# Head and first step of a token, mixer and binary-FFN kernel: taps by a broadcast transfer, another load order, norms from mean and row scale

### Which function is being tuned?

```python
gray = einsum('bchw,c->bhw', x, (0.2989, 0.587, 0.114))
edge = abs(conv(gray, scharr)).sum(axis=1) / 2          # [8, 256, 256]
h = concatenate([edge, txt], axis=1)                    # [8, 333, 256]
h = h + attn(layernorm(h))       # attn: norm, 3-tap conv over tokens, gates, scan, x + out
h = h + ffn(layernorm(h))        # 512 -> 1024 -> 1024 -> 256, weights +-1, relu * 2
layernorm = lambda v: (v - mean(v)) / sqrt(var(v) + 1e-5)
```

### What was edited?

- The taps are loaded by one transfer that broadcasts them to 128 partitions; the product with ones and its pause in the warm-up go; the warm-up is nine zero products in a row.
- Image 0: green block 1 is loaded by SyncE's queue, fourth of five, and no longer by ScalarE's.
- Head: VectorE normalises with (value - mean) * scale, without the bias. The text tile keeps its bias.
- Second image: the text tile's second norm is made by VectorE behind its last low half, no longer by ScalarE; tile 1 is normalised by ScalarE after the last high half.
- First step: the third high half before the weight conversion, the normalisation before both edge starts, one edge update more ahead of the second norm's bias. In the head the seam of block 0 of image 1 comes after two more convolution products.

```diff
-        rows_one = sb("rows_one", [1, 18])
-        ones = sb("ones", [1, P])
+        rows_taps = sb("rows_taps", [P, 18])
...
-            sp.dma_start(rows_one[:], row_pack[0:18].unsqueeze(0)).then_inc(ld_row, 16)
-            for j in range(2):
-                for c in (0, 2):
-                    sp.dma_start(img[:, 0, c, j], x[0, c, j * P:(j + 1) * P]).then_inc(ld_block[c][j], 16)
+            sp.dma_start(rows_taps[:], row_pack[0:18].partition_broadcast(P)).then_inc(ld_row, 16)
+            for c, j in ((0, 0), (2, 0), (0, 1), (1, 1), (2, 1)):
+                sp.dma_start(img[:, 0, c, j], x[0, c, j * P:(j + 1) * P]).then_inc(ld_block[c][j], 16)
...
-                           bias=nmr2[:, t:t + 1]).then_inc(norm2_ok.sem, 1)
+                           bias=nmr2[:, t:t + 1]).then_inc(norm2_ok.sem, NT - 1 if t == tiles[-1] == 1 else 1)
...
                 h0_high(0, 1)
+                h0_high(0, 2)
                 w1_convert(6, 7)
-                h0_high(0, 2)
                 h0_high(0, 3)
                 w1_convert(7, NH)
-                edge_first(2, 0, 0, edge_init.sem, edge[0])
                 normalize(1, 1)
-                edge_first(2, 0, 1, edge_init.sem, edge[1])
+                for c in range(2):
+                    edge_first(2, 0, c, edge_init.sem, edge[c])
...
-                normalize2(1, 1, (0, 1))
+                normalize2(1, 1, (0,))
                 h1_high(0, 3)
+                normalize2(1, 1, (1,))
                 edge_fold(2)
-                normalize2(1, 1, (2,))
...
-            for j in range(2):
-                act.dma_start(img[:, 0, 1, j], x[0, 1, j * P:(j + 1) * P]).then_inc(ld_block[1][j], 16)
+            act.dma_start(img[:, 0, 1, 0], x[0, 1, 0:P]).then_inc(ld_block[1][0], 16)
...
-                dve.wait_ge(first_nmr, FIRST_TILES.index(t) + 1)
-                V.tensor_scalar(norm[:, t], h0[:, t], rs1[:, 1, t:t + 1], nmr[:, 0, 1, t:t + 1],
-                                ALU.mult, ALU.add).then_inc(first_norm, 1)
+                dve.wait_ge(first_rs, FIRST_TILES.index(t) + 1)
+                V.tensor_scalar(norm[:, t], h0[:, t], mom1[:, t, 0:1], rs1[:, 1, t:t + 1],
+                                ALU.subtract, ALU.mult).then_inc(first_norm, 1)
...
-                V.tensor_scalar(norm2[:, t], FIRST_OUT[t], rs2[:, t:t + 1], nmr2[:, t:t + 1],
-                                ALU.mult, ALU.add).then_inc(first_norm2, 1)
+                V.tensor_scalar(norm2[:, t], FIRST_OUT[t], mom2[:, t, 0:1], rs2[:, t:t + 1],
+                                ALU.subtract, ALU.mult).then_inc(first_norm2, 1)
+
+            def normalize2_text_second():
+                wait(dve, pow2, 1, 1)
+                V.tensor_scalar(norm2[:, 2], h1[:, 1, 2], mom2[:, 2, 0:1], rs2[:, 2:3],
+                                ALU.subtract, ALU.mult).then_inc(second_text, 1)
...
-                edges(2, 0, 12, 13)
+                edges(2, 0, 12, 14)
                 norm2_bias(1)
-                edges(2, 0, 13, 16)
+                edges(2, 0, 14, 16)
                 h1_low(0, 3)
+                normalize2_text_second()
...
-            dve.wait_ge(rows_psum, 1)
-            V.tensor_scalar(taps[:], Bk[:, 0, 0:18], 0.5, None, ALU.mult).then_inc(taps_set, 1)
+            dve.wait_ge(ld_row, 16)
+            V.tensor_scalar(taps[:], rows_taps[:], 0.5, None, ALU.mult).then_inc(taps_set, 1)
...
             tile_stats_first(1)
-            tile_bias_first(0)
             tile_moments_first(1)
             normalize_first(0)
             V.tensor_scalar(var1[:, 0], mom1[:, :, 1], EPS, None, ALU.add).then_inc(first_var, 1)
-            tile_bias_first(1)
             normalize_first(1)
...
             for t in range(2):
-                norm2_bias_first(t)
                 normalize2_first(t)
...
                     wait(pe, ready, n, t + 1)
+                    if t == 2 and text_ready:
+                        pe.wait_ge(text_ready, 1)
...
-            keep_busy(Q[1], 2)
-            pe.wait_ge(ones_set, 1)
-            pe.wait_ge(ld_row, 16)
-            mm(Bk[:, 0, 0:18], ones[:], rows_one[:], start=True, stop=True).then_inc(rows_psum, 1)
-            keep_busy(Q[1], 6)
+            keep_busy(Q[1], 9)
...
-            pe.wait_ge(seam_rows[1], 32)
-            conv_seam(1, 0, 0)
             for dx in range(1, 3):
                 conv_rows(1, 0, 1, dx)
-            conv_seam(1, 0, 1)
+            pe.wait_ge(seam_rows[1], 32)
+            for j in range(2):
+                conv_seam(1, 0, j)
```

More of the change, by code:

```diff
@@ L203, in early_fusion_kernel @@
         ld_row = sem("ld_row")
-        ones_set = sem("ones_set")
         calm_set = sem("calm_set")
-        rows_psum = sem("rows_psum")
         ld_rows = sem("ld_rows")
@@ L255, in early_fusion_kernel @@
         first_mix = sem("first_mix")
+        second_text = sem("second_text")
         first_norm = sem("first_norm")
@@ L414, in _ @@
             nc.gpsimd.memset(table_in[:], 0.0).then_inc(table_set, 1)
-            nc.gpsimd.memset(ones[:], 1.0).then_inc(ones_set, 1)
             nc.gpsimd.memset(identw[:], 0.0).then_inc(ident_set, 1)
@@ L942, in normalize2_first @@
                 k = FIRST_TILES.index(t)
-                dve.wait_ge(first_nmr2, k + 1)
+                dve.wait_ge(first_rs2, k + 1)
                 wait(dve, h1_ok, 0, k + 1)
-                V.tensor_scalar(norm2[:, t], FIRST_OUT[t], rs2[:, t:t + 1], nmr2[:, t:t + 1],
-                                ALU.mult, ALU.add).then_inc(first_norm2, 1)
+                V.tensor_scalar(norm2[:, t], FIRST_OUT[t], mom2[:, t, 0:1], rs2[:, t:t + 1],
[4 more added lines that the diff above has]
+                                ALU.subtract, ALU.mult).then_inc(second_text, 1)
             def w0_part(f, half):
@@ L1210, in end_token_first, with transposes @@
                 return last
-            def transposes(src, ready, n, done):
+            def transposes(src, ready, n, done, text_ready=None):
                 for t in range(NT):
                     wait(pe, ready, n, t + 1)
+                    if t == 2 and text_ready:
+                        pe.wait_ge(text_ready, 1)
                     transpose_tile(src, t, done if t == NT - 1 else None)
@@ L1436, in step @@
                     layer3_text(b, late)
-                    transposes(norm2, norm2_ok, n, pe_t2)
+                    transposes(norm2, norm2_ok, n, pe_t2, second_text if first else None)
                     layer3(b, (1,), early)
```

### What does the profiler show before the change?

One profiled execution on the slowest core, in us unless ns is written; L12 is line 12 of the kernel. 1 busy time (PEld: TensorE's weight loads), 2 busy tenths in 40 slices (PEclk: granted clock), 3 DMA queues, 4 the chain that ended last, 5 costly groups with the idle time before them and its releaser, 6 DMA issues.

```text
span 337.4 us, 6023 instructions
## 1 busy us (share of the span) xinstructions
PE 332.7 (99%) x2222; PEld 239.2 (71%) x2222; DVE 269.6 (80%) x596; ACT 154.9 (46%) x272; POOL 29.7 (9%) x49
## 2 busy tenths in 40 slices
PE   8999999999999999999999999999999999999996
PEld 7867676777577866787676866777666875777665
DVE  5798999989997999889997999979998875626122
ACT  4478856067504662258513663067522644034110
POOL 5301200030001100110001100101001100000000
PEclk9999999999999999999999999999999999999999
DMA  6940041003300122001400123001200000001001
GB/s 202 327 134 0 1 127 40 2 1 99 108 2 0 42 77 92 0 1 56 149 0 0 40 62 103 0 0 43 72 2 0 12 31 2 1 0 42 2 0 40
DMA packets 15660, 16.14 MB, mean 48 GB/s; under 512 B 2375, under 2 KB 13859, under 8 KB 15639
## 3 DMA queue, kind: packets, MB, share of 16 engines
q1 hardware_dynamic: 15257, 15.52, 14.6%
q10 hardware_dynamic: 382, 0.34, 0.3%
HBM read 9.96 MB, written 2.73 MB: 38 GB/s over the span
## 4 chain that ended last, share of the span: by engine, by line
PE 85%; issue 10%; DVE 3%; POOL 1%; ACT 0%; POOLq 0%; DVEq 0%
PE psQ L1310 21%; PE psQ L1311 21%; PE psQ L1368 7%; PE psB L1235 5%; PE psA L1235 5%; PE psB L1303 5%; PE psQ L1319 2%; PE psA L1200 2%; PE psQ L1379 2%; PE psQ L1224 2%; PE psB L1242 2%; PE psA L1293 2%; PE psB L1246 1%; PE psQ L1221 1%; PE psB L1310 1%
## 5 line engine op out<-in xcount | busy, mean ns | idle before, releaser
L1310 PE MATMUL psQ<-r0h,w 128*128 128x333 f16 x512 | 145.7, 304 | 0.1
L1311 PE MATMUL psQ<-r0l,w 128*128 128x333 f16 x512 | 145.7, 304 | 0.0
L541 ACT ACTIVATE r<-psQ 128x666 f16<-128x666 f32 x32 | 23.2, 724 | 104.7 <-PE psQ L1311 104.7
L1310 PEld LDWEIGHTS psQ<-r0h,w 128*128 128x128 f16 x512 | 49.5, 97 | 26.3 <-issue 3.7
L741 DVE SCALAR_TENSOR_TENSOR edge<-gray,taps,edge 128x512 f32<-128x512 f32 x96 | 67.1, 746 | 0.2
L1311 PEld LDWEIGHTS psQ<-r0l,w 128*128 128x128 f16 x512 | 49.5, 97 | 23.2
L961 DVE SCALAR_TENSOR_TENSOR r<-psQ,r 128x666 f16<-128x666 f32 x32 | 27.3, 853 | 30.6 <-ACT r L541 30.5
L1368 PE MATMUL psQ<-w,r 128*128 128x256 f16 x224 | 26.7, 272 | 0.0
L443 POOL TENSOR_TENSOR rs<-var,neg_half 128x3 f32<-128x3 f32 x7 | 8.6, 1234 | 186.0 <-DVE var L935 186.0
L1368 PEld LDWEIGHTS psQ<-w,r 128*128 128x128 f16 x224 | 21.6, 98 | 2.9
L541 ACT ACTIVATE r0h<-psQ 128x666 f16<-128x666 f32 x24 | 17.3, 725 | 10.0 <-PE psQ L1311 6.0
(11 more groups left out here) (172 smaller groups left out, 491.1 us busy)
## 6 DMA issues: line engine op xcount, KB each, us to landing
img<-in_x_dram SPq DMA_DIRECT2D x7, 768.0 KB, 5.0
gray<-gray SPq DMA_DIRECT2D x12, 225.8 KB
out_dram<-outb SPq DMA_DIRECT2D x7, 256.0 KB
k_raw<-in_L_ffn_k_dram SPq DMA_DIRECT2D x1, 1024.0 KB, 6.5
w_in<-in_w_pack_dram SPq DMA_DIRECT2D x1, 704.0 KB, 8.0
h<-in_txt_dram SPq DMA_DIRECT2D x8, 77.0 KB
out_dram<-outb SPq DMA_DIRECT2D x7, 77.0 KB
img<-in_x_dram SPq DMA_DIRECT2D x4, 128.0 KB, 3.0
```

Of the source, the lines that this page charges most:

```text
L541: act_fn(dst[:, 2 * q:2 * q + 2, 0:S], src[:, :, 0:S], ACT.Relu).then_inc(done.sem, 1)
L1310: mm(dst, lhs, high[:, k, 0:S], start=first, stop=False)
L1311: return mm(dst, lhs, low[:, k, 0:S], start=False, stop=last)
```

### What were the times without the change?

| | |
|---|---|
| time, median of 3 | 338.88 us (338.6 to 339.08) |
| profiled execution, its own time | 339.14 us |
| its span in the profile | 337.4 us |
| TensorE (PE) busy | 332.7 us, 99% |
| VectorE (DVE) busy | 269.6 us, 80% |
| ScalarE (ACT) busy | 154.9 us, 46% |
| GpSimd (POOL) busy | 29.7 us, 9% |
| granted TensorE clock | full in all 40 slices |
| one edge update of VectorE (128x512, 96 of them) | mean 746 ns |

### What did the forecast say?

TensorE, busy for 99% of the span, was taken to end the kernel. Savings of 0.2 (head), 0.3 (first norm), 0.2 and 0.3 (first step) made 1.0, from 338.9 to 337.9 us, range 337.1 to 338.7.

### Faster or slower?

Run time went up by 0.56%.

The changed kernel took 340.94 us (median of 5 runs, 340.21 to 341.08) against 338.92 us of the kernel before; the ratio is 1.0056 with a 95% interval of 1.0046 to 1.0067. It is 2.0 us slower. (Two executions of later experiments, of 699 and 1971 us, are left out of the ratios, and without them the medians would move by less than 0.1 us.)

A forecast was written before the change was run, and what follows sets the result against it.

The forecast's parts named there:

- The head: Start of kernel: one load issue fewer on ScalarE moves its table load about 0.4 us forward; 0.2 us counted.
- First norm: Head's first normalisation: without the bias between row scale and normalisation, TensorE's wait of 0.27 us shrinks; 0.3 us counted.
- First step: TensorE's pause at 41.18 us for the third low half (0.2 us), and its wait before the late text products (0.3).
- The named danger: Edge starts after normalisation make VectorE's edges and next mix up to 1 us late, TensorE waits: 339.4 us; slower 0.09.

### Why the prediction of 337.9 us was wrong

I had forecast 1.0 us less, as a sum of four savings in the first 71 us; the kernel got 2.0 us slower, 340.94 against 338.92.

**The main cause.** The broadcast transfer of the taps lands 3.06 us after its issue, where the single-partition load was there after 1.41 us at the latest. So the taps stand 1.02 us later, and with them the bands and the first grey block, which ScalarE and VectorE make behind the first band. The nine warm-up products run out at 5.2 us, and TensorE pauses for 0.95 us ahead of its first real product. TensorE had worked at half pace since its first zero product, and the pause puts off its full pace from 7.9 to 10.5 us. With the taps and the warm-up alone put back the kernel took 338.81 us; with them alone changed it took 340.73 us. With the late taps kept and three more zero products laid over the pause it took 339.59 us, and the kernel before, with three zero products taken out, took 340.19 us against 338.87: there the pause is 0.85 us and all else is on time. So of the 2.1 us between 340.94 and 338.81, the pause with its late full pace is 1.1 us by the ratios to the kernel before and 1.35 by the medians, and the lateness by itself is the rest, 0.8 to 0.9 (by the medians 339.59 - 338.81).

**The head: I counted -0.2, it was +1.75 us.** The prediction said that the load of ScalarE's function table moves 0.4 us forward, that "the broadcast taps must land in time", and that the warm-up stays about as long. The table load did move (by 0.46 us), and the order of the image blocks did no harm. The step that failed is the condition that I wrote down and didn't price: a transfer to 128 partitions was taken to land like one to a single partition. The rows on the page had a hint: `rows_all`, by the same broadcast, took 5.8 us to landing, beside much traffic. The length of the warm-up was the second thing I had taken as fixed: it ended near 5.4 before and at 5.2 now, while the grey block that it had to reach moved to 6.1.

**What a pause costs.** I had counted waits of TensorE at their length. Here the first real product comes 0.75 us later, and the ten convolutions behind it take 1.0 us more, 6.71 us against 5.71, because the full pace comes later. In the kernel before, with three zero products taken out, the first real product came 0.22 us earlier, and the time still grew by 1.1 to 1.3 us: there the cost is the pace alone. In the run with only the taps and the warm-up changed the granted clock was 0.51, that is 1.2 GHz, from 8.6 to 11.9 us, after a stretch in which TensorE was busy for half the time. The Trainium skill, "TensorE: Matmul & The Clock Gate", Part 1, says that the array runs at half clock when it has been idle and gets the full clock only after sustained work; three traces agree, with the half pace lasting to 10.5 us where the pause is, to 7.9 us in the kernel before, and to 6.8 us with twelve warm-up products. One is otherwise: with only the taps and the warm-up changed, TensorE came out of 1.49 us of idleness at full pace (loads of 0.19 us from 6.7 us on) and fell to half pace at 8.7 us, while it was at work. So the runs show what the pause costs, and not by what rule the clock changes.

**The broadcast.** With every image load held back until the taps were there, they still needed 2.6 us. So most of the extra time comes with the 128 packets of 72 bytes, the smaller part with the traffic beside them. With only the taps and the warm-up changed, where ScalarE's queue still carries two image loads, the broadcast took 3.59 us; beside the same loads the single packet of the kernel before took at most 1.41. The Trainium skill, "DMA: Bandwidth & Descriptors", section "Why small descriptors are slow (HBM only)", says that each packet bears a fixed overhead; this trace agrees in direction, 2.6 us for 128 packets against at most 1.41 for one; how much of the 1.2 us is overhead of the packets no run shows.

**First norm: I counted -0.3, it was -0.23, less 0.16 given back.** Normalising from mean and scale took the bias out of the chain, and the last tile's transpose gained 0.23 us against the seam product. But both seam products of the next image now stand behind the two convolutions, and the residual product waits for ScalarE behind them; the first projection starts 1.68 us later than before where the transpose started 1.52 us later. I had seen the moved seam and given it no price.

```profile
20.71 0.30 PEld L1270 LDWEIGHTS psQ<-res,identw 128*128 128x128 f32 x2 [0.44 <-ACT edge_abs L483]
```

**First step: I counted -0.5, the pauses went, and it came back.** The pause near 41 us shrank by 0.27 us (the distance to the kernel before fell from 1.68 to 1.41), and the pause of 0.3 us ahead of the late text products vanished, as forecast. Six us later a new wait stands in the list of TensorE's waits of the changed kernel:

```profile
PE psQ L1310 <- DVE outb L978: 0.4, 1, 0.4
```

The next products reuse the accumulators that VectorE's output pass must read first, and that pass starts 8.13 us after GpSimd's scale where it started 7.76 us after it. TensorE had been 0.45 us ahead and lost 0.71. The step that failed: I took a removed pause of the engine that is 99% busy as time won at the end, while VectorE, about 80% busy, was what it waited for at the next meeting. This is the timeline there, of GpSimd, VectorE and TensorE, in the changed kernel and then in the kernel before:

```profile
68.47 1.28 POOL L439 TENSOR_TENSOR rs<-var,neg_half 128x3 f32<-128x3 f32 x1 [26.04 <-DVE var L930]
...
71.99 0.41 DVE L945 TENSOR_SCALAR norm<-h,mom,rs 128x256 f32<-128x256 f32 x1
...
72.75 0.69 DVE L764 TENSOR_TENSOR h<-edge_abs 128x512 f32<-128x512 f32 x1 [0.35 <-ACT edge_abs L477]
...
73.16 2.35 PE L1368 MATMUL psQ<-w,r 128*128 128x256 f16 x20
...
74.35 0.30 DVE L973 TENSOR_TENSOR textT<-psQ,textL 128x154 f32<-128x154 f32 x1
...
74.95 0.32 DVE L771 BATCH_NORM_AGGREGATE mom<-st 128x2 f32<-128x6 f32 x3 [0.30 <-issue]
...
76.60 0.75 DVE L978 SCALAR_TENSOR_TENSOR outb<-psQ,s_all,h 128x512 f32<-128x512 f32 x1
```

```profile
67.06 1.28 POOL L443 TENSOR_TENSOR rs<-var,neg_half 128x3 f32<-128x3 f32 x1 [26.32 <-DVE var L935]
...
72.20 2.35 PE L1368 MATMUL psQ<-w,r 128*128 128x256 f16 x20
...
72.95 0.30 DVE L973 TENSOR_TENSOR textT<-psQ,textL 128x154 f32<-128x154 f32 x1
73.18 0.32 DVE L776 BATCH_NORM_AGGREGATE mom<-st 128x2 f32<-128x6 f32 x3
...
74.82 0.75 DVE L978 SCALAR_TENSOR_TENSOR outb<-psQ,s_all,h 128x512 f32<-128x512 f32 x1
```

Two things meet here. VectorE had not gained what TensorE gained: at the sum of the text halves (`textT`) it runs 1.40 us behind the kernel before, TensorE's products 0.96. And just behind that sum VectorE stands idle for 0.30 us in which it waits for nothing that the profile shows ("issue"); up to there it is as far after GpSimd's scale as before, 5.88 us against 5.89, so the whole 0.37 us arises between that sum and the instruction behind it.

That the text tile's norm (0.41 us) on VectorE is to blame isn't shown: with it back on ScalarE the kernel took 339.08 us, no less than the 338.81 with it on VectorE, and the output pass started 8.10 us after the scale. The gap is there with the old taps as well (0.30 us), and with the text norm back on ScalarE it is 0.21 us, one instruction later. What makes it, and which of the reordered parts brings it, stays open; they were not tried one by one. The whole rest of the change, without taps and warm-up, moved the time by a ratio of 0.9998 (0.9988 to 1.0008).

**The named danger was another one.** I held it against the forecast that both edge starts now follow the normalisation. VectorE did wait 0.87 us for them near 46 us, but TensorE has no wait there: it cost nothing at that place.

```profile
46.24 1.41 DVE L736 SCALAR_TENSOR_TENSOR edge<-gray,taps,edge 128x512 f32<-128x512 f32 x2 [0.87 <-ACT edge L472]
```

### What carries over to other kernels?

A warm-up of TensorE has to reach the first real product, whatever that waits for: when the inputs come later, lengthen it with them, as one surplus zero product takes about 0.43 us and a pause of 0.85 us cost 1.1 to 1.3. That repairs only the pause: with three more zero products the kernel with the late taps was still 0.7 us behind the kernel before. Before a one-partition load and its spreading product are replaced by a broadcast, compare the time from issue to landing: here at most 1.41 against 3.06 us, and the spreading product had stood among the zero products, ahead of all real work. A pause taken out of TensorE's stream is only won if the engine that frees its accumulators is ahead as well; look for their next meeting before the pause is put into the sum.

### What did the runs show of the hardware?

- Three kernels with the same warm-up reached the fast pace at different times: with the old taps at 6.4 us in one profile, at 7.6 in the kernel with the text norm back on ScalarE, and at 7.9 in the kernel before. Their ten first convolutions took 4.96, 5.58 and 5.71 us, while the median times lie within 0.3 us (338.81, 339.08 and 338.87). So a difference of some tenths of a us in the head of one profile is no measure of a change.
- The granted clock read 1.00 in the warm-up and in stretches of the changed kernel in which weight loads took 0.33 to 0.34 in place of 0.19 us; near the start of a kernel the duration of single instructions is the better witness.
